# Transformer layer in split float32: the feed-forward run over two groups at once, with one Silu for each block

**Profile.** One profiled execution on the slowest core, in us unless ns is written; L12 is line 12 of the kernel. 1 busy time (PEld: TensorE's weight loads), 2 busy tenths in 40 slices (PEclk: granted clock), 3 DMA queues, 4 the chain that ended last, 5 costly groups with the idle time before them and its releaser, 6 DMA issues.

```text
span 193.0 us, 3909 instructions; the slowest of 8 cores (190.6 to 193.0 us)
## 1 busy us (share of the span) xinstructions
PE 182.6 (95%) x1418; PEld 176.8 (92%) x1418; DVE 152.4 (79%) x325; ACT 110.5 (57%) x323; POOL 71.4 (37%) x80
## 2 busy tenths in 40 slices
...
GB/s 92 225 212 218 124 279 312 264 184 320 138 149 23 111 54 90 2 15 145 0 2 56 82 80 0 59 128 109 84 3 102 82 5 0 82 3 0 82 41 41
DMA packets 12147, 19.27 MB, mean 100 GB/s; under 512 B 1504, under 2 KB 9952, under 8 KB 12128
## 3 DMA queue, kind: packets, MB, share of 16 engines
...
## 4 chain that ended last, share of the span: by engine, by line
PE 81%; DMA 10%; SPq 3%; ACT 3%; DVE 2%; issue 1%
PE psum L515 69%; DMA stage<-w_in 4%; DMA xT<-xT_in 4%; PE psum L638 4%; PE psum L612 3%; DMA qkT_last<-qkT 2%; PE psum L564 2%; PE psum L661 1%; PE psum L622 1%; SPq L431 1%; ACT qkT L737 1%; ACT w_hi L719 1%; DVE y L1044 0%; ACT y L828 0%; DVE bn L1048 0%
## 5 line engine op out<-in xcount | busy, mean ns | idle before, releaser
L515 PE MATMUL psum<-x1T_hi,w_hi 128*128 128x256 f32 x162 | 45.5, 281 | 0.0
L515 PE MATMUL psum<-x1T_hi,w_lo 128*128 128x256 f32 x162 | 45.3, 280 | 0.0
L515 PE MATMUL psum<-x1T_lo,w_hi 128*128 128x256 f32 x162 | 45.2, 279 | 0.0
L1130 POOL TENSOR_TENSOR hT_lo<-hT,hT_hi 128x256 fp32r<-128x256 f32 x36 | 28.9, 815 | 41.4 <-DVE hT_hi L1003 41.3
L791 ACT ACTIVATE half_z<-psum,cols_scaled 128x256 f32<-128x256 f32 x48 | 22.5, 470 | 18.3 <-POOL hT_lo L1130 10.9
L515 PE MATMUL psum<-w_hi,hT_hi 128*128 128x384 f32 x96 | 32.9, 342 | 0.0
L515 PE MATMUL psum<-w_hi,hT_lo 128*128 128x384 f32 x96 | 32.3, 336 | 0.0
L515 PE MATMUL psum<-w_lo,hT_hi 128*128 128x384 f32 x96 | 32.2, 336 | 0.0
L995 DVE SCALAR_TENSOR_TENSOR hT<-hT,half_z 128x256 f32<-128x256 f32 x48 | 24.4, 525 | 9.9 <-ACT hT L795 9.7
L743 ACT ACTIVATE probs<-probs,neg_max 128x128 f32<-128x128 f32 x64 | 24.9, 392 | 11.5 <-DVE neg_max L933 11.5
L515 PEld LDWEIGHTS psum<-x1T_hi,w_hi 128*128 128x128 f32 x162 | 30.4, 187 | 0.4 <-issue 0.2
...
## 6 DMA issues: line engine op xcount, KB each, us to landing
...
```

The lines of the kernel that those rows point to most:

```text
L515: done = nc.tensor.matmul(out, left[a](step), right[b](step), start=first and n == 0 and m == 0, stop=last and n == len(steps) - 1 and m == 2,
L1130: nc.gpsimd.tensor_tensor(hT_lo[:, f, :], hT[:, f % RING, :], plain(hT_hi[:, f, :]), ALU.subtract).then_inc(hT_lo_by_pool.sem, 1)
```

**Timings so far.**

- time, median of 3 runs: 195.03 us (194.15 to 195.25)
- the profiled execution: span of its slowest core: 193.0 us (cores 190.6 to 193.0)
- busy: PE, DVE, ACT, POOL: 182.6, 152.4, 110.5, 71.4 us
- granted TensorE clock, mean: 0.990 of full
- PE busy in 0-10, 10-20, 20-30, 30-40 us: 7.23, 9.38, 9.45, 9.76 us
- DVE busy in the same stretches: 1.87, 6.81, 7.54, 9.83 us
- DVE busy in 40-50, 50-60, 60-70 us: 9.09, 9.86, 9.21 us
- first up product of group 0: starts at 65.52 us
- products: up; down: 432 of 256 columns; 288 of 384 columns
- ACT half_z, tanh; one: 470, 418 ns
- DVE multiplication of the hidden block, x48: 24.4 us, 525 ns of one
- POOL low part of the hidden block, x36: 28.9 us, 815 ns of one
- DVE, one: residual1, scale by alpha1, add gamma1, x1T_lo: 548, 617, 552, 554 ns
- DVE, one: residual2, times alpha2, residual3, bn_stats, bn_aggr, eps, layernorm: 556, 646, 628, 561, 182, 154, 667 ns
- ACT table loads: 2, 1283 ns each

**Computes.**

```python
scores = jnp.einsum('bhqd,bhkd->bhqk', q, k) * scaling + attn_bias[:, None]
attn = jax.nn.softmax(scores, axis=-1)
ctx = jnp.einsum('bhij,bhjd->bhid', attn, v).transpose(0, 2, 1, 3).reshape(b, n, d)
x = _rmsnorm(x_in + ctx @ wo + bo, alpha1, gamma1)      # x*rsqrt(mean(x*x)+1e-6)*alpha + gamma
ff = jax.nn.silu(x @ w1 + b1) @ w2 + b2
x = _rmsnorm(x + ff, alpha2, gamma2)
out = _layernorm(x_in + x)
```

**Change tried.** Groups 0 and 1 share one feed-forward, and so do 2 and 3: an up product has 512 moving columns, the hidden block 512 elements, and four down sums (`down0` to `down3`, one for each tile of the pair) are open together. hT_hi and hT_lo hold 6 blocks, no longer all 12, and hT holds 6 in place of 3. The activation is one Silu with the bias b1; half_z, tanh and the multiplication are gone. The low parts are all on GpSimd. xT and x1T of a group share one buffer for each of the two slots, and x1, x1_b2, x_gamma2 and y2 of the second slot lie in buffers of the attention. So the first transposed x1 of group 0 waits for the projections of group 2, and that of group 1 for those of group 3. All lists are new.

```diff
-        RING = 3
+        RING = 6
+        KEPT = 6
+        QUADS = PAIRED * TILES
-        hT_hi = sb("hT_hi", [P, KF, NT], F32R)
+        hT_hi = sb("hT_hi", [P, KEPT, PAIRED, NT], F32R)
-        hT = sb("hT", [P, RING, NT])
+        hT = sb("hT", [P, RING, PAIRED * NT])
...
-            def ffn_up(g, f):
+            def ffn_up(p, f):
                 if f == 0:
-                    pe.wait_ge(x1T_split.sem, x1T_split.at(g, TILES))
+                    pe.wait_ge(x1T_split.sem, x1T_split.at(PAIRED * p + 1, TILES))
...
                 product(
-                    bank("up", g, f)[:, 0:NT],
+                    bank("up", p, f)[:, 0 : PAIRED * NT],
                     [lambda k, w=w: w[:, KD + k, tokens(f)] for w in (w_hi, w_lo)],
-                    [lambda k, a=a: a[:, k, :] for a in (x1T_hi, x1T_lo)],
+                    [lambda k, a=a: a[:, k, :, :].rearrange("p s n -> p (s n)") for a in (moving_hi, moving_lo)],
                     range(KD), True, True,
...
-            def ffn_down(g, n):
-                t, part = divmod(n, F2_PARTS)
+            def ffn_down(p, part, q):
+                half, t = divmod(q, TILES)
+                g = PAIRED * p + half
...
             def x1T_high(g, t):
                 act.wait_ge(x1T_done.sem, x1T_done.at(g, t + 1))
-                if g > 0:
-                    act.wait_ge(up_done.sem, up_done.at(g - 1, KF))
+                if g >= PAIRED:
+                    act.wait_ge(up_done.sem, up_done.at(0, KF))
                 else:
-                    act.wait_ge(qk_done.sem, qk_done.at(1, QK))
-                    act.wait_ge(v_done.sem, v_done.at(1, TILES))
+                    act.wait_ge(qk_done.sem, qk_done.at(g + PAIRED, QK))
+                    act.wait_ge(v_done.sem, v_done.at(g + PAIRED, TILES))
...
                 nc.scalar.activation(
-                    half_z[:, f % RING, :], bank("up", g, f)[:, 0:NT], ACT.Identity, bias=cols_scaled[:, KD + f : KD + f + 1], scale=0.5
-                ).then_inc(half_z_done.sem, 1)
-                act.wait_ge(half_z_done.sem, half_z_done.at(g, f + 1))
-                nc.scalar.activation(hT[:, f % RING, :], half_z[:, f % RING, :], ACT.Tanh).then_inc(tanh_done.sem, 1)
+                    hT[:, f % RING, :], bank("up", p, f)[:, 0 : PAIRED * NT], ACT.Silu, bias=col("b1", f)
+                ).then_inc(hT_done.sem, 1)
...
-            def hidden(g, f):
-                dve.wait_ge(tanh_done.sem, tanh_done.at(g, f + 1))
-                nc.vector.scalar_tensor_tensor(
-                    hT[:, f % RING, :], hT[:, f % RING, :], 1.0, half_z[:, f % RING, :], ALU.add, ALU.mult
-                ).then_inc(hT_done.sem, 1)
-            def hidden_high(g, f):
-                if g > 0 and f == 0:
-                    dve.wait_ge(down_done.sem, down_done.at(g - 1, TILES))
+            def hidden_high(p, f):
+                held = p * KF + f - KEPT
+                if held >= 0 and held % 2 == 0:
+                    for q in range(QUADS):
+                        dve.wait_ge(down_part[q].sem, down_part[q].at(0, held // 2 + 1))
```

More of the change, by code:

```diff
@@ L25 @@
 GROUPS = 4
-LO_ON_POOL = (0, 1, 2, 3, 4, 5, 6, 7, 11)
+PAIRED = 2
+LO_ON_DVE = ()
 SYNC_ORDER = """
[L35 to L38, removed]
+    ident.0:0 xT.1:0 rows.0:0 heads.0:0 adj.0:0 heads.0:1 wo.0:2 xT.2:0 w1.0:1 wo.0:0 w1.0:2 heads.1:0-1 adj.1:0 wo.0:1
+    x1.0:0 xT.3:0 ctx.0:0 w2.0:0 rows.0:1 ctx.0:1-2 adj.2:0 ctx.0:3 x1.1:0 w1.0:0 heads.2:0-1 w2.0:2 ctx.1:0-3 w2.0:1
+    cross.2:0 heads.3:0-1 x1.2:0 adj.3:0 x1.3:0 ctx.2:0-1 cross.2:1 ctx.2:2-3 x_gamma2.1:0 cross.3:0-1 ctx.3:0-3
+    x_gamma2.0:0 x_gamma2.2:0 x_gamma2.3:0 out.0:0-1 out.1:0-1 out.2:0-1 out.3:0-1
@@ L39 @@
 """
 TENSOR_ORDER = """
[L41 to L50, removed]
+    v.0:0-1@6,7 v.1:0@0 scores.0:0-1@1,2,3,4 qk.1:0-4@5,6,7,1,2 probsT.0:0@5,6 qk.1:5@7 qk.2:0@1 v.1:1@2 context.0:0@3
@@ new lines @@
+    scores.1:0@4,7 probsT.0:1@5,6 qk.2:1@1 context.0:1@3 qk.2:2-3@5,6 attention_out.0:0@4 scores.1:1@7,0 probsT.1:0@2,1
+    qk.2:4-5@5,6 v.2:0@3 context.1:0@7 attention_out.0:1@0 qk.3:0-1@2,1 probsT.1:1@5,6 scores.2:0-1@4,7,0,2
+    context.1:1@6 attention_out.1:0@1 qk.3:2-4@5,4,7 v.2:1@6 attention_out.1:1@5 v.3:0@1 qk.3:5@5 x1T.0:0-1@4,7 v.3:1@5
+    x1T.1:0-1@3,6 context.2:0@4 scores.3:0@7,3 up.0:0-5@6,0,2,4,6,0 attention_out.2:0@2 down0.0:0@4 context.2:1@6
+    scores.3:1@7,0 up.0:6-7@3,1 down0.0:1-2 down2.0:0@6 up.0:8@5 down1.0:0@2 down2.0:1-2 attention_out.2:1@3
@@ new lines @@
+    down3.0:0@7 down3.0:1-2 down1.0:1 context.3:0@0 down1.0:2 up.0:9-11@1,5,0 context.3:1@1 attention_out.3:0@5
+    down2.0:3 down1.0:3-4 down0.0:3-4 attention_out.3:1@0 down2.0:4-5 down0.0:5 down1.0:5 x1T.2:0-1@1,3 x1T.3:0-1@5,0
+    down3.0:3-5 up.1:0-7@4,1,3,5,0,4,2,6 down1.1:0@7 down0.1:0@1 down1.1:1 down3.1:0@3 down3.1:1 down2.1:0@5 down2.1:1
+    up.1:8@0 down0.1:1 up.1:9@4 down3.1:2 up.1:10@2 down0.1:2 down1.1:2 down2.1:2 up.1:11@6 down0.1:3-4 down1.1:3
+    down0.1:5 down1.1:4-5 down2.1:3-5 down3.1:3-5
@@ L51 @@
 """
 SCALAR_ORDER = """
[L53 to L57, removed]
@@ L58 @@
-    x1T_hi.2:0 squares2.1:0 x1T_hi.2:1 squares2.1:1 silu.2:0-2 ctxT_hi.3:1 silu.2:3-9 squares1.3:0 silu.2:10-11
-    squares1.3:1 squares2.2:0 x1T_hi.3:0-1 squares2.2:1 silu.3:0-11 last_hi.3:1 table.3:0
-    squares2.3:0 root3.3:0 squares2.3:1 root3.3:1
+    qk.0:0-5 w_hi.0:2 exp.0:0-3 qk.1:0-4 w_hi.0:4 qk.1:5 probsT.0:0 exp.0:4-7 ctxT_hi.0:0 qk.2:0 probsT.0:1 w_hi.0:1
+    exp.1:0-3 qk.2:1-2 ctxT_hi.0:1 qk.2:3 w_hi.0:6 w_hi.0:5 probsT.1:0 qk.2:4 exp.1:4 qk.2:5 exp.1:5-7 ctxT_hi.1:0
+    squares1.0:0-1 qk.3:0-1 probsT.1:1 w_hi.0:3 exp.2:0-1 ctxT_hi.1:1 exp.2:2-3 qk.3:2 w_hi.0:8 squares1.1:0-1 qk.3:3-5
@@ L61 @@
+    x1T_hi.0:0-1 x1T_hi.1:0-1 ctxT_hi.2:0 exp.2:4-7 silu.0:0-5 exp.3:0-3 ctxT_hi.2:1 squares1.2:0 silu.0:6 exp.3:4-7
+    silu.0:7-8 ctxT_hi.3:0 silu.0:9-10 ctxT_hi.3:1 silu.0:11 squares1.2:1 squares1.3:0-1 squares2.0:0 x1T_hi.2:0-1
+    x1T_hi.3:0-1 silu.1:0 squares2.0:1 squares2.1:0-1 silu.1:1-9 last_hi.3:1 silu.1:10-11 squares2.2:0 table.3:0
+    squares2.2:1 squares2.3:0-1 root3.3:0-1
 """
 VECTOR_ORDER = """
-    xT_split.1:0 v.0:0 add_adj.0:0 max.0:0 add_adj.0:1 max.0:1 xT_split.2:0 norm.0:0-1 v.0:1 w_lo.0:2 add_adj.0:2
@@ L64 @@
[L64 to L83, removed]
+    xT_split.1:0 v.0:0-1 add_adj.0:0 max.0:0 add_adj.0:1 max.0:1 w_lo.0:2 xT_split.2:0 norm.0:0-1 add_adj.0:2-3
@@ new lines @@
+    turn.2:2-3 hidden_hi.0:0-2 add_adj.3:0 max.3:0 add_adj.3:1 hidden_hi.0:3-5 max.3:1 v.3:0 ctxT_lo.2:1 v.3:1
+    norm.3:0-1 turn.3:0-1 residual1.2:0 add_adj.3:2-3 max.3:2-3 residual1.2:1 norm.3:2-3 turn.3:2-3 ctxT_lo.3:0
+    hidden_hi.0:6 x1_scaled.2:0 hidden_hi.0:7-10 ctxT_lo.3:1 x1.2:0 hidden_hi.0:11 residual1.3:0-1 x1_scaled.2:1 x1.2:1
+    x1_scaled.3:0-1 x1.3:0-1 y2.0:0-1 x1T_lo.2:0-1 x1T_lo.3:0-1 y2.1:0-1 hidden_hi.1:0 z.0:0 hidden_hi.1:1 z.0:1
+    out.0:0 hidden_hi.1:2-5 z.1:0 hidden_hi.1:6 z.1:1 out.0:1 out.1:0 hidden_hi.1:7-8 last.3:1 hidden_hi.1:9-11 out.1:1
@@ L183, in build @@
         root = sb("root", [P, 2, TILES])
[L185 to L188, removed]
+        mean_square = sb("mean_square", [P, 2, QUADS])
+        rstd = sb("rstd", [P, 2, QUADS])
+        moments = sb("moments", [P, QUADS, 2])
+        rstd3 = sb("rstd3", [P, QUADS, 2])
         bn = sb("bn", [P, 6])
@@ L205, in build @@
         xT_in = signal("xT_in", 16)
-        x1_in = signal("x1_in", 16)
-        x_gamma2_in = signal("x_gamma2_in", 16)
+        x1_in = [signal(f"x1_in{s}", 16) for s in range(PAIRED)]
+        x_gamma2_in = [signal(f"x_gamma2_in{s}", 16) for s in range(PAIRED)]
         adj_in = signal("adj_in", 16)
@@ L210, in build @@
         context_moved = signal("context_moved", 16 * 2 * TILES)
-        out_stored = [signal(f"out_stored{t}", 16) for t in range(TILES)]
+        out_stored = [signal(f"out_stored{q}", 16) for q in range(QUADS)]
         PIECES = [(name, k) for name in ("qk", "v", "wo", "w1", "w2") for k in range(KD)]
@@ L232, in build @@
         up_done = signal("up_done", KF)
-        down_done = signal("down_done", TILES)
+        down_part = [signal(f"down_part{q}", F2_PARTS) for q in range(QUADS)]
         qk_evacuated = signal("qk_evacuated", QK)
@@ L277, in build @@
         out_ready = signal("out_ready", TILES)
-        hT_lo_by_pool = signal("hT_lo_by_pool", len(LO_ON_POOL))
-        x_gamma2_done = signal("x_gamma2_done")
+        hT_lo_by_pool = signal("hT_lo_by_pool", KF - len(LO_ON_DVE))
+        x_gamma2_done = [signal(f"x_gamma2_done{s}") for s in range(PAIRED)]
         x_bo_done = signal("x_bo_done")
@@ L296, in plain, with by_tile, kept, slot @@
             return ap.bitcast(F32)
-        def xT_parts(g):
-            return (x1T_hi, x1T_lo) if g == 1 else (xT_hi, xT_lo)
+        xT = xT_or_x1[:, 0 : KD * NT].rearrange("p (k n) -> p k n", k=KD)
+        qkT_flat = [qkT[:, slot, :, :].rearrange("p c n -> p (c n)") for slot in range(2)]
+        def by_tile(ap):
+            return ap.rearrange("p (t d) -> p t d", t=TILES)
```

(108 more changed lines are left out.)

194 lines of the change are left out of this document (99 added, 95 removed).

**Predicted.** TensorE was taken to bound the kernel from about 30 us to the last product at 186.8 us. Stream, join, tail and front: 195.0 - 1.4 + 1.7 + 1.2 - 0.6 = 195.9 us, range 192.3 to 199.0.

**Effect.** Run time went up by 7.7%.

| | before | after |
|---|---|---|
| time, median | 194.94 us (4 runs) | 209.87 us (4 runs, 209.54 to 210.16) |
| span of the cores, profiled execution | 190.6 to 193.0 us | 199.6 to 206.7 us |
| first up product starts, by core | 63.1 to 65.5 us | 78.9 to 86.0 us |
| from there to the end of the span | 127.5 us (127.5 to 127.7) | 120.7 us (120.6 to 120.7) |
| mean granted clock, slowest core | 0.990 | 0.961 |

The change is slower by 7.7% (ratio 1.0768, 95% interval 1.0736 to 1.080); 195.9 us had been forecast, with 199.0 as the upper bound.

What follows compares the result with a forecast made beforehand.

Steps and rivals of the forecast that it cites:

- The stream of products: TensorE's up products: 216 of 512 columns in place of 432 of 256 save 49.5 against 50.8 us, -1.4 us.
- The activation: ScalarE's two instructions per half block and VectorE's 24.4 us of multiplications, dropped, aren't on the path that sets the end.
- GpSimd keeps up: GpSimd takes all 24 low parts, about 1.6 us each, against some 4 us of products per block: no stall.
- The join: Ahead of the first up product, which needs x1 of two groups, VectorE has more to do: +1.7 us.
- About 6 us of TensorE's work: TensorE has about 6 us more to do ahead of the first up product, which would start at 71.5 us.
- The tail: After the last product VectorE would end 4.7 us later, where it took 3.8 us; with its waits +1.2 us.
- the front: Start of the kernel: earlier moves of the heads may save 0.6 us.

**Why the prediction was wrong.**

The prediction was slower by 0.5% (195.9 us, 192.3 to 199.0), and the change is slower by 7.7%: the direction came out by luck, since the main cause stood in no step.

**The main cause.** The new list of SyncE puts a 48 KB move of the attention's context behind two large loads in the same queue. TensorE stands still for it for 4.9 to 6.3 us, from 39 to 41.5 us on, and works on at half its clock for up to 9.5 us after. With nothing but that move put ahead of the loads, the kernel took 201.5 us in place of 209.9 (200.1 in a second set of runs); with one of the two loads ahead, 205.6; with the wait left in and filled with products whose result is thrown away, so that the clock stayed up on six of eight cores, 205.3. So 8.4 of the 14.9 us come from this queue order, about half of them as clock.

**The rest**, 5 to 7 us of the time (3.4% and 2.7% over the kernel before in two sets of runs) and some 4 us of the mean core, lies all but 0.65 us ahead of the first up product. There the late cores show smaller waits of TensorE, and a lower clock in the stretch behind the longest of them (0.81 to 0.85). Shown: less of VectorE's work doesn't bring it back (200.1 and 200.0 us with and without four subtractions of 1.67 us), and the move of the last two heads, issued behind 768 KB of weights, holds TensorE for 1.8 to 2.0 us on single late cores. Moving the second tile's context ahead as well brought back half a microsecond at most. Not shown: how much of the rest is this one move, as no run had it alone ahead of the loads, nor why some cores have the long waits and others none.

Step by step:

- *The stream of products gains 1.4 us.* The rate was off. One of 512 columns took 0.233 us, not 0.229, so 216 of them save 50.8 - 50.3 = 0.5 us, and with 256 columns in the paired kernel no loss was measured (200.3 against 201.5 us). The extrapolation was a line through 256 and 384 columns, whose spacings, read from starts given to 0.01 us, hold it only to a few ns; and those few ns were the whole gain. "TensorE: Matmul & The Clock Gate" of the Trainium skill, section "Back-to-back issue gap", gives N / 2.4 + 2.5 ns for one product alone, which would be an estimate of 216 ns at 512, and about 131 ns for each product of a stream with its weight loads. The trace, which is such a stream, has 233 ns and agrees with neither; the measurement decides.
- *The activation isn't on the path.* Right. ScalarE lost 17.6 us of busy time and VectorE 23 us, and the part from the first up product on, where that work lies, isn't shorter: 120.7 us, where 120.05 were due by TensorE's work.
- *GpSimd keeps up, 1.6 us a block.* Right: 1.41 us.
- *The join costs 1.7 us, for VectorE has 4.3 us more to do ahead of it.* The wrong engine. VectorE is indeed nearly full there, but taking four steps of 1.67 us from it gave nothing: the first up product started at 72.5 to 77.8 us, against 72.4 to 77.2. TensorE was the one to be followed, wait by wait, and the longest of its waits there that the profile puts down to a cause, 1.4 to 2.0 us, were for transfers.
- *About 6 us of TensorE's work move ahead of the first up product.* Too little: 7.45 us. On the slowest core, from whose 65.5 us the 71.5 us of the prediction was worked out, the start due was 73.0 us; that 71.4 us is what was due in the mean core is chance. The fastest core of the kernel with the move ahead of the loads reached 71.8 us.
- *The tail grows by 1.2 us.* Too much: from the last product's start to VectorE's last step it went from 3.65 to 3.97 us. Right in kind, since the four tiles' last steps queue on VectorE.
- *TensorE hardly idles, and the front saves 0.6 us by earlier moves of the heads.* This is the step that failed. The sum has no term for a wait of TensorE on a transfer; it measured 4.9 to 6.3 us, on every core. SyncE's list was read for moves of the heads that came earlier, and credited; the same list was not read for moves that came later. Nor can the credit be seen: the first products that need these heads start at 19.4 to 21.1 us before and at 19.6 to 21.1 us after. `ctx.0:0 w2.0:0 rows.0:1 ctx.0:1` stood in the new list, and the profile before had what was needed to see the danger: 9.2 us to landing for 768 KB of weights, 12.4 for the 960 KB of rows, 3.0 and 3.4 for the two halves of the move in front of them.
- *The clock* stood in no step. Its mean over the slowest core's span went from 0.990 to 0.961, and with the wait filled by products the kernel took 4.6 us less.

That a lasting wait costs twice, as idle and as clock, is what "TensorE: Matmul & The Clock Gate" of the Trainium skill, section "HAM oscillation — how this bites in real kernels", tells of waits for transfers between groups of products. The trace agrees: 6.1 us idle, then half clock up to 57 us.
